# Second attention of a two-layer transformer kernel: scores issued one head ahead, and a third of the difference of the two maps on GpSimd

**Profile.** The page is one execution under the profiler, slowest core; times in us unless marked ns, Lnnn a source line. Parts: engine busy times, 40 slices in busy tenths (PEclk is TensorE's granted clock), DMA queues, the critical chain, the costliest instruction groups (busy, mean ns, idle before and its releaser), DMA issues.

```text
span 1479.9 us, 30768 instructions
## 1 busy us (share of the span) xinstructions
PE 1318.6 (89%) x10052; PEld 1256.5 (85%) x10052; DVE 1120.7 (76%) x2721; ACT 809.2 (55%) x2584; POOL 384.6 (26%) x305
## 2 busy tenths in 40 slices
PE   5999999999999999997898588888888777999997
PEld 5989999999999999996888577777777776999997
DVE  5778888887878788885667488887888874666665
ACT  4555555555555555554333378876787872333333
POOL 1003424150605142342434123212220223111111
PEclk9999999999999999998999889998999986999999
DMA  6410101010000000012221533334332400000101
GB/s 215 143 53 4 32 0 32 0 32 0 14 18 14 18 14 18 14 56 91 89 68 43 157 114 109 103 96 138 92 105 79 128 16 28 22 21 23 41 21 36
DMA packets 49324, 84.99 MB, mean 57 GB/s; under 512 B 4832, under 2 KB 23824, under 8 KB 49232
## 3 DMA queue, kind: packets, MB, share of 16 engines
q1 hardware_dynamic: 43648, 62.41, 14.2%
q0 software_dynamic: 5488, 22.01, 4.9%
q10 hardware_dynamic: 144, 0.02, 0.0%
HBM read 56.89 MB, written 30.15 MB: 59 GB/s over the span
## 4 chain that ended last, share of the span: by engine, by line
PE 51%; DVE 26%; issue 12%; ACT 5%; POOL 4%; DMA 1%; DVEq 0%; ACTq 0%; POOLq 0%; SPq 0%
PE bank L1304 40%; DVE nmax L1113 6%; DVE work L1131 3%; PE bank L1401 2%; ACT bank L684 2%; DVE work L1001 1%; DVE ratio L1125 1%; PE bank L1488 1%; DVE nmax L976 1%; DVE pt L1011 1%; POOL W L523 1%; DVE h L916 1%; PE bank L1318 1%; PE bank L1493 1%; ACT work L769 1%
## 5 line engine op out<-in xcount | busy, mean ns | idle before, releaser
L1304 PE MATMUL bank<-h,W 128*128 128x256 f32 x3360 | 470.4, 291 | 21.4 <-DVE h L916 15.2
L1304 PEld LDWEIGHTS bank<-h,W 128*128 128x128 f32 x3360 | 429.3, 195 | 26.7 <-issue 22.0
L487 POOL TENSOR_TENSOR raw<-raw 128x660 f32<-128x660 f32 x105 | 173.3, 1651 | 283.0 <-DVE raw L994 279.1
L769 ACT ACTIVATE work<-bank,nmax 128x128 f32<-128x128 f32 (+1 forms) x512 | 209.2, 429 | 39.9 <-DVE nmax L1113 39.7
L1113 DVE TENSOR_REDUCE nmax<-bank 128x2 f32<-128x256 f32 (+1 forms) x256 | 129.7, 548 | 63.0 <-PE bank L1493 62.9
L679 ACT ACTIVATE ot<-bank 128x256 fp32r<-128x256 f32 x128 | 49.4, 386 | 203.5 <-PE bank L1304 203.5
L455 POOL TENSOR_TENSOR rstd<-ve,mhalf 128x2 f32<-128x2 f32 x33 | 24.3, 736 | 493.3 <-DVE ve L892 493.3
L684 ACT ACTIVATE bank<-bank,nmax 128x256 f32<-128x256 f32 x256 | 114.4, 447 | 33.9 <-DVE nmax L976 33.5
L1304 PE MATMUL bank<-qk 128*128 128x256 f32 x768 | 116.3, 288 | 16.1 <-DVE work L1001 16.1
L1304 PE MATMUL bank<-W,h 128*128 128x512 f32 (+1 forms) x480 | 125.0, 384 | 0.0
L1304 PE MATMUL bank<-pt,W 128*128 128x256 f32 x816 | 120.7, 286 | 1.6 <-DVE pt L1239 1.6
(11 more groups left out here) (174 smaller groups left out, 2685.6 us busy)
## 6 DMA issues: line engine op xcount, KB each, us to landing
stack_rows<-qk SPq DMA_DIRECT2D x64, 256.0 KB, 2.9
x_next<-x_steps SPq DMA_DIRECT2D x32, 256.0 KB, 2.9
W<-stack_rows SPq DMA_DIRECT2D x16, 512.0 KB, 4.2
spare<-x_steps POOLq DMA_DIRECT2D x25, 256.0 KB, 3.2
raw<-wqkv SPq DMA_DIRECT2D x12, 512.0 KB, 4.3
x_steps<-xn SPq DMA_DIRECT2D x24, 256.0 KB, 2.1
v<-stack_rows SPq DMA_DIRECT2D x32, 128.0 KB, 4.5
W<-stack_rows SPq DMA_DIRECT2D x32, 128.0 KB, 4.5
```

The lines of the kernel that those rows point to most:

```text
L487: nc.gpsimd.tensor_tensor(decoded, decoded, entries(j), ALU.add).then_inc(pchain, 1)
L769: last = nc.scalar.activation(pc[:, i % 2, m, t * P:t * P + keys], scores(i, t)[:, m * keys:(m + 1) * keys], ACT.Exp, bias=nmax1[:, i % 2, ...
L1304: ins = nc.tensor.matmul(ps, w(j, wp), m(j, mp), start=(first and j == 0 and a == 0), stop=(last and j == n - 1 and a == 2), **kw)
```

**Starting point.**

| | before |
|---|---|
| median of 3 runs | 1475.09 us (1474.37 to 1479.53) |
| profiled execution, its own time | 1481.51 us |
| its span in the profile | 1479.9 us |
| mean granted TensorE clock | 0.959 of full speed |
| busy, whole span: PE, DVE, ACT, POOL | 89%, 76%, 55%, 26% |

**Computes.**

```python
q1, k1, q2, k2 = (heads(t, HEAD_DIM) for t in (q1, k1, q2, k2))     # HEAD_DIM = 8
v = heads(v, 2 * HEAD_DIM)
lam = jnp.exp(jnp.dot(lambda_q1, lambda_k1)) - jnp.exp(jnp.dot(lambda_q2, lambda_k2)) + LAMBDA_INIT
A1 = _causal_sdpa(q1, k1, v)
A2 = _causal_sdpa(q2, k2, v)
diff = A1 - lam * A2
rms = jnp.sqrt(jnp.mean(diff * diff, axis=-1, keepdims=True) + EPS)
diff = diff / rms
diff = (1.0 - LAMBDA_INIT) * diff
out = diff.transpose(0, 2, 1, 3).reshape(Bx, Tx, Cfull)
return out @ Wproj
```

**Change tried.**

- TensorE issues the scores of head i+1 in step i, after the transposes of head i-2 and before the product with the values; the values of an item come before its scores.
- ScalarE takes the exponentials of head i before the copy of the transposed head i-2.
- VectorE makes the difference for the second block of query rows alone (128x256). The first block (128x128) goes to GpSimd in two operations, a product with the ratio and an addition, and the transposes wait for both engines.
- The maps have three places instead of two, the ratio four instead of two.
- GpSimd's program is cut into head steps: the power over 32 columns comes in three pieces, the splits of weights in pieces of 512 columns. In the feed-forward layer its next input is fetched one item ahead.
- The projection of the item before comes one head step later (DIFF_AT 9 becomes 10).

```diff
-NORM_AT, PREP_AT, NARROW_AT, OUT_AT, DIFF_AT = 0, 3, (5, 7), 3, 9
+NORM_AT, PREP_AT, NARROW_AT, OUT_AT, DIFF_AT = 0, 3, (5, 7), 3, 10
...
+        pc_places = (work[:, 0:768], work[:, 768:1536], pt_f[:, 0:768])
+        def pc(i):
+            return pc_places[SCORES_IN[i % H1]].rearrange("p (m n) -> p m n", m=2)
...
+            def first_rows(b, n):
+                pool.wait_ge(e_rat, at(e_rat, b, n))
+                nc.gpsimd.tensor_scalar(pc(n)[:, 1, 0:P], pc(n)[:, 1, 0:P], ratio[:, n % 4, 0:1], None, ALU.mult
+                                        ).then_inc(e_scaled, 1)
+                pool.wait_ge(e_scaled, at(e_scaled, b, n))
+                nc.gpsimd.tensor_tensor(pc(n)[:, 0, 0:P], pc(n)[:, 0, 0:P], pc(n)[:, 1, 0:P], ALU.add
+                                        ).then_inc(e_first, 1)
...
+            def head_step(b, i):
+                if b and i == 0:
+                    first_rows(b - 1, H1 - 1)
+                elif i and b < B:
+                    first_rows(b, i - 1)
+                if b < B and i == 1:
                     rstd_stage(2 * B + b + 1)
+                if b < B and i == 3:
                     early(b + 1)
...
+                if b and i == OUT_AT + 1:
                     pool.wait_ge(d_read, at(d_read, b - 1))
                     nc.gpsimd.tensor_tensor(square[:, :, :], y_t[:, :, :], y_t[:, :, :], ALU.mult
                                             ).then_inc(d_square, 1)
+                if b and OUT_AT + 3 <= i < OUT_AT + 6:
                     pool.wait_ge(rms_in, at(rms_in, b - 1))
-                    nc.gpsimd.tensor_tensor(ssum[:, :], ssum[:, :], mhalf[:, :], ALU.pow).then_inc(rms_ok, 1)
-                    pool.wait_ge(rms_ok, at(rms_ok, b - 1))
+                    cols = slice(*((0, 11), (11, 22), (22, 32))[i - OUT_AT - 3])
+                    nc.gpsimd.tensor_tensor(ssum[:, cols], ssum[:, cols], mhalf[:, cols], ALU.pow).then_inc(rms_ok, 1)
...
+                    if i >= 11 and 512 * ((i - 11) // 2) < min(PIECE, EK * C - (b - 1) * PIECE):
+                        weight_part(b, i - 11)
...
                     dve.wait_ge(e_rat, at(e_rat, b, n))
-                    for t in range(TT):
-                        lo, hi = t * P, t * P + (t + 1) * P
-                        last = nc.vector.scalar_tensor_tensor(
-                            out=pc[:, n % 2, 0, lo:hi], in0=pc[:, n % 2, 1, lo:hi],
-                            scalar=ratio[:, n % 2, t:t + 1], in1=pc[:, n % 2, 0, lo:hi], op0=ALU.mult, op1=ALU.add)
-                    last.then_inc(e_diff, 1)
+                    nc.vector.scalar_tensor_tensor(out=pc(n)[:, 0, P:3 * P], in0=pc(n)[:, 1, P:3 * P],
+                                                   scalar=ratio[:, n % 4, 1:2], in1=pc(n)[:, 0, P:3 * P],
+                                                   op0=ALU.mult, op1=ALU.add).then_inc(e_diff, 1)
...
                     pe.wait_ge(e_diff, at(e_diff, b, n))
+                    pe.wait_ge(e_first, at(e_first, b, n))
                     pe.wait_ge(t_ok, at(t_ok, b, n - 1))
...
                     last.then_inc(t_full, 1)
+                if cur and i + 1 < H1:
+                    score(b, i + 1)
+                elif cur and following:
+                    score(b + 1, 0)
```

More of the change, by code:

```diff
@@ L126, in program @@
         rall = sb("rall", [P, H1, TT])
-        ratio = sb("ratio", [P, 2, TT])
+        ratio = sb("ratio", [P, 4, TT])
         ssum = sb("ssum", [P, 32])
@@ L143, in program @@
         v = sb("v", [P, 2, 2, TT, 512], F32R)
-        pt = sb("pt", [P, 2, 2, TT, T], F32R)
+        with nc.sbuf_tensor("pt", [P, 2, 2, TT, T], F32R) as pt:
+            pass
+        pt_f = sb("pt_f", [P, 2048])
         mask_r = sb("mask_r", [P, P], F32R)
@@ L198, in gated @@
             return work[:, (512, 768, 1536, 1792)[k % 4]:][:, 0:T]
-        pc = work[:, 0:1536].rearrange("p (s m n) -> p s m n", s=2, m=2)
+        pc_places = (work[:, 0:768], work[:, 768:1536], pt_f[:, 0:768])
+        def pc(i):
+            return pc_places[SCORES_IN[i % H1]].rearrange("p (m n) -> p m n", m=2)
         v1 = work[:, 1536:2048].rearrange("p (t n) -> p t n", t=TT)
@@ L338, in program @@
         e_full, e_max, e_exp, e_diff = sem("e_full", H1), sem("e_max", H1), sem("e_exp", 2 * H1, OFF), sem("e_diff", H1)
+        e_first, e_scaled = sem("e_first", H1), sem("e_scaled", H1)
         e_rec, e_rec1, e_rat = sem("e_rec", 2), sem("e_rec1", H1), sem("e_rat", H1)
         t_full, t_ok, av_done = sem("t_full", H1), sem("t_ok", H1, OFF), sem("av_done", H1, OFF)
-        rms_in, rms_ok, d_ok, dt_full, dr_hi, dr_lo = (sem(n) for n in ("rms_in", "rms_ok", "d_ok", "dt_full", "dr_hi", "dr_lo"))
+        rms_in, d_ok, dt_full, dr_hi, dr_lo = (sem(n) for n in ("rms_in", "d_ok", "dt_full", "dr_hi", "dr_lo"))
+        rms_ok = sem("rms_ok", 3)
         early_in = sem("early_in", 16)
@@ L551, in _, with next_input @@
             zeros = [a[:, n:n + 1024] for a in (q_first, q_second) for n in range(0, 4096, 1024)]
-            for b in range(B):
+            def next_input(b):
                 pool.wait_ge(xn_ok, at(xn_ok, B + b))
@@ L557, in _ @@
                 pool.dma_start(x_early, x_steps[B + b + 1]).then_inc(early_in, 16)
[L558 to L561, removed]
+            next_input(0)
+            pool.wait_ge(raw2_used, NB)
+            for j in range(RING):
+                fetch(j)
+            for b in range(B):
                 rstd_stage(B + b + 1)
+                if b < B - 1:
+                    next_input(b + 1)
+                else:
+                    pool.wait_ge(xn_ok, at(xn_ok, 2 * B))
                 link(nc.gpsimd.memset(zeros[b].bitcast(F32), 0.0))
@@ L584, in early, with weight_part, selector @@
                 pool.dma_start(x_early, x_steps[2 * B + b + 1]).then_inc(early_in, 16)
-            early(0)
-            for b in range(B + 1):
-                if b < B:
+            def first_rows(b, n):
[5 more added lines that the diff above has]
+                                        ).then_inc(e_first, 1)
+            def weight_part(b, i):
+                lo = (b - 1) * PIECE + 512 * (i // 2)
+                n = min(512, EK * C - lo)
+                part = raw[:, (b - 1) % 2, 512 * (i // 2):512 * (i // 2) + n]
+                hi, low = WDD[:, 0, lo:lo + n], WDD[:, 1, lo:lo + n]
+                if i % 2 == 0:
+                    link(nc.gpsimd.tensor_copy(hi, part))
+                else:
+                    link(nc.gpsimd.tensor_tensor(low, part, hi.bitcast(F32), ALU.subtract))
+            def selector():
+                link(nc.gpsimd.memset(flat[:, 0:EI], 0.0))
+                for lo in (0, 32):
+                    rows = flat[lo:lo + E1, 0:EI]
+                    link(nc.gpsimd.memset(rows, 1.0))
+                    for cmp, base, sign in ((ALU.is_ge, 0, 1), (ALU.is_ge, I1 - 1, -1)):
+                        link(nc.gpsimd.affine_select(out=rows, in_=rows, compare_op=cmp, fill=0.0, base=base,
+                                                     pattern=[[sign, EI]], channel_multiplier=-sign * I1))
+                link(nc.gpsimd.tensor_copy(sel, flat[:, 0:EI]))
+            def head_step(b, i):
[4 more added lines that the diff above has]
+                if b < B and i == 1:
                     rstd_stage(2 * B + b + 1)
+                if b < B and i == 3:
                     early(b + 1)
-                if b == B:
+                if b == B and i == 0:
                     router(0)
-                if b:
+                if b and i == OUT_AT + 1:
                     pool.wait_ge(d_read, at(d_read, b - 1))
@@ L596, in _ @@
                                             ).then_inc(d_square, 1)
+                if b and OUT_AT + 3 <= i < OUT_AT + 6:
                     pool.wait_ge(rms_in, at(rms_in, b - 1))
-                    nc.gpsimd.tensor_tensor(ssum[:, :], ssum[:, :], mhalf[:, :], ALU.pow).then_inc(rms_ok, 1)
-                    pool.wait_ge(rms_ok, at(rms_ok, b - 1))
+                    cols = slice(*((0, 11), (11, 22), (22, 32))[i - OUT_AT - 3])
+                    nc.gpsimd.tensor_tensor(ssum[:, cols], ssum[:, cols], mhalf[:, cols], ALU.pow).then_inc(rms_ok, 1)
+                if b and i == OUT_AT + 6:
+                    pool.wait_ge(rms_ok, at(rms_ok, b - 1, 2))
                     yv = y_t[:, :, :].rearrange("p t (h d) -> p t h d", h=H1)
@@ L602, in _ @@
                     nc.gpsimd.tensor_tensor(yv, yv, rr, ALU.mult).then_inc(d_ok, 1)
[L603 to L611, removed]
-                if 0 < b <= 3:
-                    k = b - 1
-                    lo, width = k * PIECE, min(PIECE, EK * C - k * PIECE)
-                    load_split(raw[:, k % 2], w_d[:, lo:lo + width], WDD, lo, width, wd_ok)
+                if b == 0 and i == OUT_AT + 3:
+                    selector()
+                if 0 < b <= 3:
+                    if i == 0:
+                        lo, width = (b - 1) * PIECE, min(PIECE, EK * C - (b - 1) * PIECE)
```

(79 more changed lines are left out.)

**Forecast.** The prediction took a ring through TensorE, VectorE and ScalarE to pace the second attention; with VectorE about 310 us, level with TensorE, and imperfect overlap, the stretch would take 345 us, 37 us less: 1438 us, range 1408 to 1465.

**After the run.** Faster: a run takes 1.3% less time than it did.

The changed kernel takes 1459.82 us, median of 4 runs (1449.78 to 1461.85); the kernel before, on the same chip, 1477.18 us (1474.37 to 1479.53). The ratio is 0.9867, 95% interval 0.9826 to 0.9909: 17 us less, where 37 had been forecast. The execution that was profiled is the quickest of the changed kernel (1449.78 us, span 1448.0 us), so its stretches are some 10 us short of the median in all.

The account below looks back on a forecast made before the run.

Parts of the forecast that it names:

- 37 had been forecast: Second attention: the stretch of 382.4 us was to take 345 us, 37 us less.
- Scores ahead: Second attention: scores ready a head ahead were worth up to 59 us of VectorE's idle time before the maximum.
- TensorE becomes the floor: Second attention: VectorE alone would need about 280 us, less than TensorE's 312.5, so at most 70 us could go.
- The 45 us by which VectorE was to be relieved: Second attention: the difference's 128x128 piece, 0.351 us a head, leaves VectorE, 45 us for 128 heads.
- GpSimd's price: Second attention: GpSimd's two operations hold VectorE perhaps 0.25 us a head, 32 us in all, bringing it to about 310 us.
- The strongest way to the other side: Transposes wait for GpSimd's in-order queue; if its pair is late in most heads, about 1490 us; slower by over 0.5%: 0.09.

**Why the prediction was right in direction and too large in size.**

The kernel became faster, by 17 us instead of 37. The main cause of the gain is the order of the scores on TensorE: with the whole difference on VectorE and ScalarE's old order (copy of an older head before a younger head's exponentials), scores in their step took 1461.8 us and scores a head ahead 1437.1 us. The main cause of what is missing is that two other parts of the change, ScalarE's new order and the first rows on GpSimd, give back 23 us. The sum, by medians:

| kernel | us | step |
|---|---|---|
| before (measured beside the next two) | 1477.5 | |
| feed-forward fetch, third place, GpSimd in pieces, later projection | 1461.8 | -15.7 |
| and scores a head ahead | 1437.1 | -24.7 |
| and ScalarE's exponentials before the copy | 1446.7 | +9.6 |
| and the first rows on GpSimd: the changed kernel | 1459.8 | +13.1 |

By the ratios to the kernel before (0.9900, 0.9737, 0.9799 and 0.9867) the steps are about -15, -24, +9 and +10 us. So scores ahead, ScalarE's order and the first rows on GpSimd come to no more than 2 to 5 us together, and most of the 17 us net are the first line of the sum, on which the prediction had put no price. That the time came out inside the range, near its upper end, is to that extent luck.

Point by point:

- Scores ahead take VectorE's wait for the mask matmul away: right as a mechanism, too large as a term. Up to 59 us had been allowed for. Moved ahead alone, with ScalarE's old order, they took the wait from 50.4 to 13.8 us and were worth 24.7 us. In the changed kernel the wait stayed at 54.6 us, against 62.9 us before. The wait was taken as an average over heads, but sat in few steps: in a plain step, 1.98 to 2.09 us long, ScalarE and VectorE each already worked without a pause, and nothing was to be had there from scores ahead. The long step 3 of an item went from 5.49 to 3.45 us when scores alone were moved ahead.
- "TensorE becomes the floor": this failed. TensorE is busy 290 of 362 us in the changed kernel and waits for ScalarE's copy (28 us in 200). What sets the plain step is a ring through ScalarE, because the change also put a head's exponentials before the copy of an older head. The transposes follow that copy and the scores follow the transposes. Two heads take 4.56 us. The prediction had the order in the diff and gave it no price. It costs 9.6 us beside scores ahead, and 42 us without them (1504.0 against 1461.8 us). With scores in front of the transposes, and all else as changed, the kernel took 1444.0 us.
- The 45 us by which VectorE was to be relieved were mis-sized (and the sum slipped: 319.7 less 45 is 275, not 280), and brought nothing in this kernel. The two operations of the difference took 0.75 us together, since they overlap, and the one that is left 0.49 us: 0.26 us a head, 33 us. VectorE's busy time fell by 22.6 us, and with the whole difference back on VectorE the kernel was not slower but 13 us faster (1446.7 us). That the relief can never pay is not shown: with scores in front of the transposes and the first rows on GpSimd, plain steps (those with no work of a neighbouring item) took 1.94 us, less than the 2.05 us that VectorE needs with the whole difference. Scores ahead, ScalarE's old order and the first rows on GpSimd together were not run.
- GpSimd's price was looked for in the wrong place. 32 us of VectorE's time were set down for GpSimd's two operations holding VectorE up, 0.25 us a head. This pair, a product and an addition, takes 0.61 to 0.89 us and 0.46 us, and VectorE's own difference mostly stays at 0.48 us beside it. There it is GpSimd's product that stretches, from 0.61 us alone to 0.89 us beside VectorE's difference, which had started 0.07 us earlier. VectorE is held where GpSimd's operation began first: its ratio took 0.46 us instead of 0.22 beside an addition that had started 0.01 us earlier. But that is rare: all ratios together took 35.3 us, against 34.0 us before. The page "SBUF — State Buffer" of the Trainium skill, section "Who interferes with whom", says that a VectorE instruction with two SBUF inputs contends with a GpSimd instruction that reads SBUF, and that the order of issue decides which of them blocks. The trace agrees: the 0.89 us were GpSimd's, as second, and the 0.46 us VectorE's, as second.
- The strongest way to the other side named the real cost: GpSimd takes its work in order, and the transposes wait. It was priced for most heads. It happens in the steps of an item in which a 2.1 us piece of the power -1/2 stands ahead of the pair, and behind the selector of the first item (GpSimd is taken for 11 us). With the power left out the kernel took 1444.9 us instead of 1459.8. By the step times of the two profiles the power makes about 8 us of that, and the first item is 4.3 us shorter without the pair; so this queue accounts for nearly all of the 10 to 13 us that the pair costs. What VectorE's shorter busy time without the power (297.1 to 288.9 us) adds was not told apart from it.
- Not counted at all: the feed-forward layer. Its next input is asked for 1.79 us behind a power instead of 6.95 us, and the layer takes 15.38 instead of 16.10 us per item. With the old order put back the changed kernel took 1465.6 us, 5.7 us more.

What stays open: of the 15.7 us in the first line of the sum some 10 us are not the feed-forward layer's. They belong to the third place of the maps, to GpSimd's pieces, to the projection's later step or to the first item's values (the only ones that come before their scores: those of the later items follow the scores of heads 0 and 1); these weren't tried one by one. The projection's later step is no plain gain: step 10 went from 5.17 to 2.43 us, but steps 8, 11, 14 and 15 grew, and the six items between the first and the last took 288.1 us together instead of 289.5. The first item and the last are 2.6 and 4.2 us shorter.

**What to carry to other kernels.**

An average wait per head says little about what a change may gain: take the step times apart first, and ask of each kind of step what fills it. When work is issued ahead on one engine, follow the new order around the whole ring, since an operation moved ahead still waits for the slowest thing that stands before it. Work that is handed to an idle engine waits behind everything in that engine's queue, and cutting that queue into pieces helps only if a piece is shorter than the slack of the one who waits.

**What was not expected of the hardware.**

In the changed kernel, the items between the first and the last took 43.2 to 44.0 us or 45.7 to 47.0 us. Most of the difference lies in step 4, which takes 2.90 us in some of them and 4.5 to 4.8 us in others, where the granted clock is at half, its lower level of 1.2 GHz, for 3.4 to 6.8 us near it. Four windows of the changed kernel: the first 6.7 us of the third item and the 6.8 us behind them, then the same of the fourth.

```profile
922.70:929.40 6.70, 5.10 (x43) 5.00 (x44) 6.30 (x23) 4.48 (x21) 3.74 (x6) 1.00 0.76 215
929.40:936.20 6.80, 5.90 (x49) 5.41 (x48) 6.58 (x18) 6.80 (x30) 4.67 (x8) 1.00 0.45 119
966.70:973.40 6.70, 5.09 (x43) 4.98 (x44) 6.30 (x23) 4.49 (x21) 3.73 (x6) 1.00 0.73 227
973.40:980.20 6.80, 6.80 (x34) 6.80 (x35) 5.37 (x15) 4.41 (x19) 3.79 (x7) 0.51 0.23 66
```

TensorE was busy 5.10 and 5.09 us in the 6.7 us before, at the full clock, and then got 1.00 in one item and 0.51 in the other. The granted clock of the whole kernel differs from run to run: it was 0.975 in the execution of 1449.8 us and 0.964 in those of 1461.5 and 1461.9 us.

The power on GpSimd takes longer with more columns: 0.73 us for 2 columns, 2.15 us for 11 and 5.45 us for 32, where a product of constants of 11 columns took 0.21 us.
